# Four graph-attention layers: the cosine layer's mask summed into its dot products, and its reciprocals shared between two engines

### Which function is being tuned?

```python
norm2 = jnp.linalg.norm(x, ord=2, axis=2, keepdims=True)
dots = jnp.einsum('bnd,bmd->bnm', x, x)
denom = jnp.einsum('bni,bmi->bnm', norm2, norm2) + bias
cos = beta * (dots / denom)
mask = (1.0 - adj) * -1000000000.0
P = jax.nn.softmax(cos + mask, axis=1)          # over n
out = jnp.einsum('bnm,bmd->bnd', P, x)
x = layernorm(x + out)
```

### What was edited?

In COSINE the dot products are left open in PSUM and the mask is summed into the same banks, with a negated identity; the operand of one side is scaled by beta beforehand. VectorE then has one pass per half tile, a product with the reciprocal that also takes the maximum, and a small negation of that maximum. In tiles with n % 4 == 2 VectorE makes the reciprocal itself, with its reciprocal instruction over 2048 columns, after a pass that makes the denominator. The last fold and mix of a row layer are run by the next layer after its first tiles, and the side steps get new places from tables.

```diff
+        scaled = (adj_in[:, 0, :].bitcast(F32), probs[:, 1, :])
...
+        FINISH_SLOTS = (
+            (0, 1, 1, 2, 2, 3, 4),
...
+        UNIT_SLOTS = (
+            (12, 13, 14, 15, 16, 17, 18, 22, 23, 24, 25, 26),
...
+                if layer == COSINE and u < 4:
+                    if by_act:
+                        eng.activation(scaled[s][:, chunk], src, ACT.Identity, scale=beta_scale[:])
+                    else:
+                        eng.tensor_scalar(scaled[s][:, chunk], src, beta_scale[:], None, ALU.mult)
...
             def dots(n, hf):
...
-                    mm = pe.matmul(ps[:, at + up * BANK:at + (up + 1) * BANK], feat_t[rows, s, t * P:(t + 1) * P],
-                                   feat_t[rows, s, col:col + BANK], start=True, stop=True)
-                mm.then_inc(c_dots, 1)
+                    pe.matmul(ps[:, at + up * BANK:at + (up + 1) * BANK], scaled[s][rows, t * P:(t + 1) * P],
+                              feat_t[rows, s, col:col + BANK], start=True, stop=False, skip_group_check=True)
+
+            def edges(n, hf):
+
+                s, t = n // T, n % T
+                at = r.bank(n, hf) if cosine else place(n, hf)
+                eye = minus_ident_b if cosine else ident_b
+                for u in range(8):
+                    mm = pe.matmul(ps[:, at + u * P:at + (u + 1) * P], mask_f[:, s, hf * 8 + u, t * P:(t + 1) * P],
+                                   eye[:], start=(u % 4 == 0 and not cosine), stop=(u % 4 == 3), skip_group_check=True)
+                mm.then_inc(c_edges, 1)
...
+            def by_vector(self, n):
+
+                return n % GROUP == 2
...
             def times_recip(n, hf):
...
-                dve.scalar_tensor_tensor(probs_t[:, n % GROUP, cols], ps[:, at:at + HALF], less_beta[:],
-                                         r.recip(n)[:, cols], ALU.mult, ALU.mult).then_inc(c_used, 1)
...
+                dve.tensor_tensor_reduce(probs_t[:, n % GROUP, cols], ps[:, at:at + HALF], r.recip(n)[:, cols],
+                                         GROW, first, ALU.mult, ALU.max, lowest[:, n % 2, hf:hf + 1]).then_inc(c_used, 1)
+
+            def less_highest(n):
+
+                dve.wait_ge(c_used, r.used(n, 1))
+                dve.tensor_scalar(lowest[:, n % 2, 2:3], lowest[:, n % 2, 1:2], -1.0, None,
+                                  ALU.mult).then_inc(c_highest, 1)
+
+            def recip(n):
+
+                if n >= r.steps or not r.by_vector(n):
+                    return
...
+                dve.wait_ge(c_used, r.used(n - 2, 1))
...
+                dve.tensor_scalar(dst, query[:, s, :], norms[:, s, t:t + 1], cos_cols[:, 1:2],
+                                  ALU.mult, ALU.add).then_inc(c_denom, 1)
+                dve.wait_ge(c_denom, at)
+                dve.reciprocal(dst, dst).then_inc(c_recip_dve, 1)
 
             def items(n):
...
                 if cosine:
                     times_recip(n, 0)
                     times_recip(n, 1)
-                add_mask(n, 0)
-                add_mask(n, 1)
+                    less_highest(n)
+                else:
+                    add_mask(n, 0)
+                    add_mask(n, 1)
+                if cosine:
+                    recip(n + 1)
...
                     normalize(n)
+                    if n == 1:
+                        tail_before(0)
                     r.side(side_vector, dve, n, 1)
```

More of the change, by code:

```diff
@@ L70, in build @@
         ident_b = sb("ident_b", [P, P], FP8)
+        minus_ident_b = sb("minus_ident_b", [P, P], FP8)
         ones = sb("ones", [P, P])
@@ L215, in finished_before, with finish_steps, turn_here, units_before @@
             return q * PER_PAIR + sum(STEPS[j // 2] for j in range(i))
[L217 to L232, removed]
-        def units_at(k, h):
-            if k + 1 >= STAGES:
-                return []
-            return [u for u in range(UNITS[layer_of(k + 1)]) if unit_at(k, u) == h]
+        FINISH_SLOTS = (
[8 rows of a table added]
+        )
+        TURN_SLOTS = (1, None, None, 8, 4, None, None, 6)
+        UNIT_SLOTS = (
[8 rows of a table added]
+        )
+        UNITS_BY_ACT = ((0, 2, 4, 6), (0, 2, 4, 6), (), (), (0,), (), (0, 2, 4, 6), (0, 2, 4, 6))
+        def finish_steps(k, h):
+            return [f for f, slot in enumerate(FINISH_SLOTS[k % PAIR]) if k > 0 and slot == h]
+        def turn_here(k, h):
+            return k > 0 and TURN_SLOTS[k % PAIR] == h
+        def units_at(k, h):
+            late = [(k, u) for u, slot in enumerate(UNIT_SLOTS[(k - 1) % PAIR]) if k > 0 and slot == 2 * T + h]
+            early = [(k + 1, u) for u, slot in enumerate(UNIT_SLOTS[k % PAIR]) if k + 1 < STAGES and slot == h]
+            return (late if layer_of(k) in (NODES, LINE) else []) + early
+        def units_before(k):
+            return sum(slot < 2 * T or layer_of(k) not in (NODES, LINE) for slot in UNIT_SLOTS[(k - 1) % PAIR]) if k > 0 else UNITS[NODES]
         def unit_by_act(k, u):
@@ L243, in unit_by_act @@
                 return False
-            return k < 0 or layer_of(k) in (NODES, COSINE) and u % 2 == 0
+            return u in UNITS_BY_ACT[k % PAIR]
         made_by_unit, out_by_unit = {}, {}
@@ L415, in norm_scalar, with finish_tensor @@
                 act.activation(stat_a[:], stat_a[:], ACT.Exp, scale=-0.5).then_inc(finished, 1)
-        def finish_tensor(pe, k, f, banks):
+        def finish_tensor(pe, k, banks):
             layer = layer_of(k)
-            if (layer, f) not in ((LINE, 3), (COSINE, 1)):
-                return
             turn = k // PAIR * 4 + (2 if layer == COSINE else 0) + k % 2
@@ L551, in side_tensor @@
         def side_tensor(pe, k, h, r=None):
-            if k > 0:
+            if turn_here(k, h):
                 def banks(bank):
                     return r.await_bank(pe, ("folded", k, bank)) if r and r.heads else side_bank(k, bank)
-                finish_tensor(pe, k - 1, h - finish_at(k), banks)
-            for u in units_at(k, h):
+                finish_tensor(pe, k - 1, banks)
+            for j, u in units_at(k, h):
                 if r and r.heads:
@@ L560, in side_tensor, with banks @@
                     at = side_bank(k, u)
-                    if u >= 2:
-                        pe.wait_ge(*out_by_unit[k + 1, u - 2])
-                prepare_tensor(pe, k + 1, u, at)
-        def side_scalar(act, k, h, r=None):
[L566 to L570, removed]
+                    if u < 2:
+                        pe.wait_ge(*out_by_unit[k, UNITS[layer_of(k)] - 2 + u])
+                    else:
+                        pe.wait_ge(*out_by_unit[j, u - 2])
+                    if layer_of(k) in (LINE, COSINE) and k % 2 == 0:
+                        pe.wait_ge(r_mixed, r.rows_before // FOLD)
+                prepare_tensor(pe, j, u, at)
+        def side_scalar(act, k, h, r=None):
+            for f in finish_steps(k, h):
+                finish_scalar(act, k - 1, f)
+            for j, u in units_at(k, h):
+                if unit_by_act(j - 1, u):
+                    prepare_out(act, True, j, u, r.at["side", k, u] if r is not None and r.heads else side_bank(k, u))
         def side_vector(dve, k, h, r=None):
             heads = r is not None and r.heads
[L574 to L582, removed]
+            def banks(bank):
+                return r.at["folded", k, bank] if heads else side_bank(k, bank)
+            for f in finish_steps(k, h):
+                finish_vector(dve, k - 1, f, banks)
+            for j, u in units_at(k, h):
+                if layer_of(j) == COSINE and u == 4:
+                    diag_vector(dve, j)
+                if not unit_by_act(j - 1, u):
+                    prepare_out(dve, False, j, u, r.at["side", k, u] if heads else side_bank(k, u))
         r_scores = sem("r_scores")
@@ L667, in table @@
                     if self.heads:
-                        if h - finish_at(k) == 3 and layer_of(k - 1) == LINE:
+                        if turn_here(k, h):
                             for bank in range(2):
                                 order.append((("folded", k, bank), (finished, finished_before(k - 1) + 4 + bank)))
-                        for u in units_at(k, h):
-                            order.append((("side", k, u), out_by_unit[k + 1, u]))
+                        for j, u in units_at(k, h):
+                            order.append((("side", k, u), out_by_unit[j, u]))
                     if self.quad_of(n) is not None:
@@ L682, in table @@
                 g = self.steps // FOLD - 1
-                order.append((("fold", g), (r_fold_out, self.g0 + g + 1)))
-                order.append((("back", g), (r_mixed, self.g0 + g + 1)))
+                for key, at in ((("fold", g), SIDE[0]), (("back", g), SIDE[1])):
+                    self.at[key], self.freed[key] = at, None
                 for g, (key, reader) in enumerate(order):
@@ L713, in scores @@
```

(129 more changed lines are left out.)

36 lines of the change are left out of this document (16 added, 20 removed), and 14 rows, old and new, of tables (FINISH_SLOTS, UNIT_SLOTS).

### What did one profiled run look like?

How to read it: one execution, slowest core, us unless ns; L and a number is a source line. 1 busy time by engine, 2 the same in 40 slices (tenths; PEclk the granted TensorE clock), 3 DMA queues, 4 the chain that set the end, 5 groups by cost and what they waited for, 6 DMA issues and landing times. The chain is left out here.

```text
span 5767.5 us, 90091 instructions
## 1 busy us (share of the span) xinstructions
PE 5129.1 (89%) x36012; PEld 3012.5 (52%) x36012; DVE 4472.7 (78%) x7116; ACT 4636.9 (80%) x4911; POOL 24.1 (0%) x16
## 2 busy tenths in 40 slices
PE   6789999987778999998877899999887789999987
PEld 5446656543544665654354466565435446656542
DVE  6878777778877777777887777777788777787778
ACT  6778888878878888887887888887788778888777
POOL 0000000000000000000000000000000000000000
PEclk9989999999989999999998999999998899999999
DMA  4200000000410000000051000000005100000000
GB/s 153 94 1 1 1 1 1 1 1 23 158 69 1 1 1 1 1 1 1 23 175 52 1 1 1 1 1 1 1 23 183 44 1 1 1 1 1 1 1 8
DMA packets 55391, 149.16 MB, mean 26 GB/s; under 512 B 38208, under 2 KB 38592, under 8 KB 38592
## 3 DMA queue, kind: packets, MB, share of 16 engines
q1 hardware_dynamic: 54976, 143.41, 7.2%
HBM read 139.20 MB, written 4.19 MB: 25 GB/s over the span
## 5 line engine op out<-in xcount | busy, mean ns | idle before, releaser
L967 DVE COPY turned<-ps 128x512 f32<-128x512 f32 x1792 | 1139.3, 685 | 718.3 <-PE ps L749 715.9
L749 PE MATMUL ps<-ident,probs 128*128 128x128 f32 x10240 | 1328.0, 282 | 192.1 <-ACT probs L856 94.8
L749 PEld LDWEIGHTS ps<-ident,probs 128*128 128x128 f32 x10240 | 1117.1, 142 | 694.0 <-issue 392.9
L847 ACT ACTIVATE probs<-ps,head_bias 128x1024 f32<-128x1024 f32 x1024 | 1138.0, 1112 | 357.8 <-PE ps L723 347.8
L856 ACT ACTIVATE probs<-probs,lowest 128x2048 f32<-128x2048 f32 x640 | 1283.8, 2006 | 0.7 <-DVE lowest L945 0.6
L763 PE MATMUL ps<-turned,nodes 128*64 128x256 f32 x10240 | 1261.0, 389 | 4.1 <-ACT folded_in L877 2.2
L723 PE MATMUL ps<-feat_t,query 64*128 64x512 f32 x4096 | 1032.3, 615 | 4.0 <-DVE lowest L1239 2.6
L763 PEld LDWEIGHTS ps<-turned,nodes 128*64 128x64 f32 x10240 | 688.1, 138 | 398.4 <-issue 120.0
L955 DVE CUSTOM_DVE_ANT_0 probs<-probs,mask,lowest 128x1024 f32<-128x1024 f32 x512 | 657.7, 1285 | 76.1 <-DVE lowest L955 2.5
L868 ACT ACTIVATE turned<-ps 128x512 f32<-128x512 f32 x768 | 451.7, 601 | 232.1 <-PE ps L749 232.0
L955 DVE CUSTOM_DVE_ANT_0 probs<-probs,mask 128x1024 f32<-128x1024 f32 x512 | 622.5, 1216 | 5.3 <-ACT probs L847 5.3
(11 more groups left out here) (134 smaller groups left out, 3753.7 us busy)
## 6 DMA issues: line engine op xcount, KB each, us to landing
adj_in<-in_adj SPq DMA_DIRECT2D x128, 1024.0 KB, 4.8
nodes<-in_x SPq DMA_DIRECT2D x8, 512.0 KB, 4.2
out<-tmp_a SPq DMA_DIRECT2D x8, 512.0 KB, 3.9
wv_sb<-in_wv SPq DMA_DIRECT2D x2, 64.0 KB, 2.2
probs<-in_wq_t SPq DMA_DIRECT2D x2, 64.0 KB, 2.3
probs<-in_wk_t SPq DMA_DIRECT2D x2, 64.0 KB, 2.4
probs<-in_bv SPq DMA_DIRECT2D x1, 128.0 KB, 3.2
w_sb<-in_w SPq DMA_DIRECT2D x2, 32.0 KB, 2.0
```

The source lines that it names most:

```text
L749: mm = pe.transpose(ps[:, at + u * P:at + (u + 1) * P], probs[:, r.slot(n), j * P:(j + 1) * P], ident[:])
L847: act.activation(probs[:, r.slot(n), cols], ps[:, S0 + hf * HALF:S0 + (hf + 1) * HALF], ACT.Prelu, bias=head_bias[:, s, t, head:head + 1], ...
L967: dve.tensor_copy(turned[:, p % 2, j0:j0 + size, (n % 2) * P:(n % 2 + 1) * P], ps[:, at:at + size * P].rearrange("p (a b) -> p a b", a=siz ...
```

### How long did it take before?

| | before |
|---|---|
| time, median of three runs | 5765.84 us (5765.07 to 5773.04) |
| profiled execution, its own time | 5769.29 us |
| its span | 5767.5 us |
| busy: TensorE / VectorE / ScalarE | 5129.1 / 4472.7 / 4636.9 us |
| the same as shares of the span | 89% / 78% / 80% |
| L1223, product with reciprocal, VectorE, two a tile | 256 x 1279 ns |
| L1239, mask and minimum, VectorE, two a tile | 128 x 1217 ns and 128 x 1284 ns |
| L1205, L1210, normalising, VectorE, each tile of COSINE | 158 ns and 255 ns |
| L1171, exponential, ScalarE, COSINE and LINE | 256 x 1992 ns |

### What was expected?

The prediction took the cosine layer to be bound by a chain through VectorE, ScalarE and TensorE, none full. It summed 5766 + 100 (cosine loss) - 64 (layer borders) to about 5800 us, between 5640 and 5920.

### What happened to the run time?

Run time went up by 3.0%.

The changed kernel takes 5940.67 us (5931.43 to 5945.81), the kernel before 5766.86 us on the same chip; the ratio is 1.0298, 95% interval 1.028 to 1.0316. It is slower by 174 us.

A forecast was written before the change was run, and what follows sets the result against it.

The forecast's parts named there:

- The reciprocal: VectorE's reciprocal over 2048 columns in every fourth cosine tile, estimated at 11.7 us from 5.7 ns a column.
- the denominator pass: VectorE's pass making the denominators before its reciprocal in the cosine layer, up to 2.5 us; 14 us with the reciprocal.
- VectorE's work: VectorE's load for four cosine tiles: 4 x 3.3 + 14 = 27 us, 31 us with about 4 us of side steps.
- The moved tails and borders: Fold waits removed at layer starts: some 4 us at each of 16 layer borders, 64 us given back.
- the loss in the cosine layer: Four cosine tiles take 31 to 36 us, before 29.9; over 32 groups 35 to 195 us lost, taken as 100.
- the wait behind the reciprocal on ScalarE: In the cosine layer, ScalarE must finish exponentials and two further reciprocals before VectorE's next passes; four tiles 31 to 36 us.
- strongest way to the other side: Cosine-layer reciprocal costs only 2 us, four tiles 24 to 26 us, kernel near 5550 us; chance of faster 0.34.

### Why was the prediction right in direction and too small in size?

The main cause: VectorE's reciprocal of 2048 columns takes 12.95 us, 14.3 us with its denominators, and in one tile of four it relieves ScalarE of only 3.99 us (2.08 + 1.91). With ScalarE making all of them and nothing else undone, the kernel took 5544.5 us; with VectorE's share it takes 5940.7 us, so that share costs 396 us. With VectorE's reciprocal cut to 256 of its columns, at 1.75 us, and the other columns left without one, the kernel took 5545.6 us.

The forecast was 5800 us, 5640 to 5920 us, slower with a chance of 0.59. Point by point:

- The reciprocal was put at 11.7 us from 158 ns for one column and 198 ns for eight, and 14 us with the denominator pass. It is 12.95 and 14.3 us. The sum was right and decided the direction, with some luck: the reciprocal was put 1.25 us too low, and its denominators, 1.34 us, up to 1.2 us too high. The Trainium skill describes the reciprocal as an iterative divide with a repeat count of eight (VectorE: DVE Perf Modes, First, the fixed hardware budget); it gives no time for a column, which here is 6.25 ns.
- VectorE's work was put at 27 us for four tiles, and 31 us with side steps. In one group of four tiles that holds no side steps it is 27.07 us; over the first pair's cosine layer it is 234.79 us for eight groups, 29.3 us. Right, slightly too much.
- The moved tails and borders were to give back 64 us. From the start of each pair to its cosine layer the changed kernel gained 13.8, 16.8, 16.4 and 20.2 us, 67.2 us in all. The size is right, in good part by luck. The wait that it was worked out from, 4.54 us before the fold's mix at the start of the cosine layer, is gone:

```profile
1238.56 0.69 DVE L1019 SCALAR_TENSOR_TENSOR part<-ps,inv 128x512 f32<-128x512 f32 x1
```

  But in the trace of the kernel before, VectorE has this wait at eight borders and not sixteen, 36.6 us in all, and four of the eight lie inside the cosine layer, behind its first pass. Ahead of the cosine layer it explains 18 of the 67 us; the rest, from the other moved side steps or from what the tails held up elsewhere, was not separated.
- The step that failed is the loss in the cosine layer, counted as 31 to 36 us for four tiles and taken as 100 us in all, which is 33 us a group. It measured 294.1 / 8 = 36.8 us a group, and 234 us in all. The work was not under-counted; the idle time was. The sum left VectorE some 2 us of idle time a group (33 less 31), so that the long reciprocal would fill most of the gaps that were there, 42.6 / 8 = 5.3 us a group. Instead the gaps grew to 7.3 us, 58.2 us of 293 in a layer. The forecast looked for the wait behind the reciprocal on ScalarE, which had to finish exponentials and two further reciprocals. The profile shows it on TensorE: its next product waits for a normalisation that comes only after the reciprocal, so it idles 12.4 us, and then does product, dots and masks in order, in one group for 7.9 us (3.68 + 3.17 + 1.07), before VectorE can read the tile after next. This chain was missed. VectorE's wait for TensorE grew from 24.9 to 39.9 us in a layer, which is 15.0 of the 15.6 us of added idle time. With the reciprocal in two pieces of 6.55 us the idle time fell back to 45.3 us a layer and the kernel to 5890.2 us, 50 us less. No run put TensorE's product behind its dots, so that order as the cause of the wait is read from the trace and not tested.
- Part of that chain is the clock, also missed: after the 12 us TensorE is granted 0.50 of its clock. With TensorE kept busy on repeated dots the kernel took 5910.6 us, 30 us less, net of what the repeats cost. Neither the clock nor the reciprocal's coming in one piece is the main cost: most of the loss is the work itself, 42 of the 58 us that the first pair's cosine layer lost.
- The forecast's strongest way to the other side, a reciprocal of about 2 us, groups of 24 to 26 us and a time near 5550 us, did not come, as the reciprocal is not that short; as a statement on the rest of the change it was right: with the reciprocal cut to 1.75 us a group took 24.7 us and the kernel 5545.6 us. The single pass, together with the moved steps, is worth 224 us (5768.7 us before, measured beside it, to 5544.5 us with ScalarE making every reciprocal). Of this the starts of the layers put some 152 us in the cosine layers (236.8 to 196.4 us in the first) and most of the rest ahead of them; the pass and the moved steps were not undone one by one. One part of the change turned this gain into a loss.

### What carries over to other kernels?

Before work is moved to an engine that has idle time, multiply the instruction out at its own slope, from two sizes in the trace, and compare it with the time that it takes off the other engine: here 14.3 us were given for 3.99 us. Even a price below the relief is not always enough: with the reciprocal cut to 1.75 us, 3.1 us with its denominators, the kernel was no faster (5545.6 us) than with ScalarE doing it all (5544.5 us). Then ask what stands behind the long instruction on its own engine: here a normalisation of 0.4 us and the next tile's maximum, behind 13 us of reciprocal, which held up TensorE for 12.4 us and ScalarE for 11.3 us. Do not count an engine's idle time as free for new work until you know which wait makes it: here 42 us of work were added to a layer with 43 us of gaps, and the gaps grew to 58 us. With VectorE's passes over the dots halved and every reciprocal on ScalarE, ScalarE was busy 190 of 195 us of the layer, and that was the bound to work on.

### What did the runs show of the hardware?

VectorE's reciprocal in fp32, on 128 rows at once, took 1753 ns for 256 columns, 6553 ns for 1024 and 12953 ns for 2048, which is 6.25 ns a column from one to the next in both steps (4800 / 768 and 6400 / 1024) and some 0.15 us fixed; the multiply-add that made the denominators took 1340 ns for 2048 columns, 0.65 ns each. ScalarE's logarithm and exponential together, 3.99 us for 2048 columns, are 3.2 times as fast as VectorE's reciprocal alone. The Trainium skill advises VectorE's reciprocal in place of ScalarE's own (ScalarE: Activation LUTs, What it computes), for accuracy; on cost, no run here had ScalarE's own function, but its exp(-ln(x)) was the cheaper way here. TensorE, after 12.4 us without work, was granted 0.50 of its clock, and eight products of 512 columns took 3.68 us, where they took 1.94 us at 1.00; kept busy through such a stretch it stayed at 1.00.
